# Decoder layer with Fourier-domain attention: float32r parts for the cumulative sum and the key projection, wide spectra, products in place, new engine orders

**Profiler page.** One profiled execution on the slowest core, in us unless ns is written; L12 is line 12 of the kernel. 1 busy time (PEld: TensorE's weight loads), 2 busy tenths in 40 slices (PEclk: granted clock), 3 DMA queues, 4 the chain that ended last, 5 costly groups with the idle time before them and its releaser, 6 DMA issues. The chain is left out here.

```text
span 1275.2 us, 28425 instructions
## 1 busy us (share of the span) xinstructions
PE 1141.7 (90%) x9284; PEld 913.3 (72%) x9284; DVE 1065.5 (84%) x2333; ACT 832.3 (65%) x1314; POOL 619.6 (49%) x1005
## 2 busy tenths in 40 slices
PE   3278899999999999999999999999864899999997
PEld 2266677777777777777777777776532688888886
DVE  5258999999999999999999999998621798899885
ACT  0134677777777777777777777777643566677664
POOL 1544545545555455554555545553201465655662
PEclk8689999999999999999999999999956999999999
DMA  3018556666557665566655666557503123332221
GB/s 110 30 41 181 138 122 146 148 142 154 125 143 147 140 153 126 143 147 140 152 127 143 147 141 156 126 131 148 132 14 99 52 85 96 99 98 84 89 91 42
DMA packets 135740, 150.71 MB, mean 118 GB/s; under 512 B 10113, under 2 KB 115073, under 8 KB 135681
## 3 DMA queue, kind: packets, MB, share of 16 engines
q1 hardware_dynamic: 135680, 149.96, 48.6%
HBM read 89.63 MB, written 60.29 MB: 118 GB/s over the span
## 5 line engine op out<-in xcount | busy, mean ns | idle before, releaser
L881 DVE TENSOR_REDUCE neg_max<-n_pair 128x4 f32<-128x1024 f32 x256 | 311.5, 1217 | 45.6 <-PE n_pair L652 43.2
L718 ACT ACTIVATE probs<-t_pair 128x1024 f32<-128x1024 f32 x256 | 262.3, 1024 | 54.0 <-PE t_pair L670 51.3
L554 PE MATMUL bank<-wf,hT 128*128 128x256 f32 x1152 | 173.5, 300 | 0.0
L554 PEld LDWEIGHTS bank<-wf,hT 128*128 128x128 f32 x1152 | 154.5, 193 | 2.8
L652 PE MATMUL n_pair<-k_stack,q_stack 48*128 48x256 f32 x1024 | 130.0, 332 | 22.3 <-DVE neg_max L881 22.1
L692 PE MATMUL bank<-probs,v_sb 128*32 128x256 f32 x2048 | 143.1, 399 | 0.2 <-ACT probs L718 0.2
L652 PEld LDWEIGHTS n_pair<-k_stack,q_stack 48*128 48x128 f32 x1024 | 77.4, 186 | 72.4 <-issue 37.0
L1075 POOL TENSOR_TENSOR o_sb<-q_rows,heads 128x256 f32<-128x256 f32 x64 | 47.2, 737 | 154.7 <-DVE heads L895 154.7
L789 ACT ACTIVATE spec<-bank 128x512 f32<-128x512 f32 x96 | 57.5, 599 | 91.4 <-PE bank L554 91.4
L670 PE MATMUL t_pair<-q_stack,k_stack 51*128 51x256 f32 x1024 | 107.9, 289 | 10.2 <-ACT probs L718 6.4
L1029 POOL TENSOR_TENSOR sq<-spec 128x512 f32<-128x512 f32 x96 | 102.5, 1068 | 28.2 <-ACT spec L789 26.4
(11 more groups left out here) (155 smaller groups left out, 2847.6 us busy)
## 6 DMA issues: line engine op xcount, KB each, us to landing
k_scratch<-k_parts SPq DMA_DIRECT2D x32, 512.0 KB, 2.8
q_scratch<-q_parts SPq DMA_DIRECT2D x32, 512.0 KB, 3.3
k_stack<-k_scratch SPq DMA_DIRECT2D x64, 256.0 KB, 5.2
q_stack<-q_scratch SPq DMA_DIRECT2D x64, 256.0 KB, 6.5
x_sb<-in_x SPq DMA_DIRECT2D x32, 256.0 KB, 2.8
cT<-in_ctx SPq DMA_DIRECT2D x32, 256.0 KB, 2.9
k_stack<-k_scratch SPq DMA_DIRECT2D x64, 128.0 KB, 4.1
q_stack<-q_scratch SPq DMA_DIRECT2D x64, 128.0 KB, 7.2
```

Of the source, the lines that this page charges most:

```text
L554: last = pe.matmul(bank[:, s * D:(s + 1) * D], left[:, part, c, s * P:(s + 1) * P], right[:, other, c], start=(start and s + c + part + ot ...
L718: act.activation(probs[:, 2 * (j % 4):2 * (j % 4) + 2].rearrange("p h s n -> p (h s n)"), t_pair[:], ACT.Exp, scale=SOFTMAX_SCALE).then_in ...
L881: v.tensor_reduce(neg_max[:, st.slot(off), :, 2 * j:2 * j + 2].rearrange("p s c -> p c s"), n_pair[:].rearrange("p (c s n) -> p c s n", c= ...
```

**Old kernel.**

| What | Value |
|---|---|
| Time, median of 3 runs | 1280.14 us (1278.49 to 1283.11) |
| The profiled execution's own time; its span | 1277.22 us; 1275.2 us |
| Mean granted TensorE clock | 0.956 of full speed |
| Busy share of the span: TensorE, VectorE, ScalarE, GpSimd | 90%, 84%, 65%, 49% |
| ScalarE copy of one spectrum, 128x512 (L789) | mean 0.60 us |
| GpSimd subtraction of the low query part, 128x512 (L1021) | mean 1.35 us |
| Idle time of TensorE before the cumulative sum, from 300 to 900 us | 10.1 us, 22 times, behind GpSimd's bound (L1013) |
| Idle time of TensorE before the maxima's scores, from 300 to 900 us | 11.3 us, 30 times, behind VectorE's maxima (L881) |

**Reference program.**

```python
# 1. Fourier attention on layernorm(x)
query, keys, values = (unit_projection(h @ W.T + b) for ...)   # fft, divide by |f| + 1e-8, ifft
x_k = bind(keys, values)               # product of spectra
s   = jnp.cumsum(x_k, axis=1)          # over the rows
x   = x + unbind(s, query)             # product with the conjugate spectrum
# 2. cross attention, 16 heads of 16, on layernorm(x) and ctx
Qp = Q @ Wq + bq;  Kp = K @ Wk + bk;  Vp = Kp @ Wv + bv
O  = Qh + softmax(Qh Kh^T / 4) Vh
O  = layernorm(O); O = O + gelu(O @ Wo + bo); x = x + layernorm(O)
# 3. channel mix with a shift by one row
x  = x + sigmoid(xr @ W_r.T) * (relu(xk @ W_k.T)**2 @ W_v.T)
```

**Patch.**

- The context is split into float32r parts (ScalarE copies the high part, GpSimd subtracts the low one), and the key projection is three float32r products; the same is done with `bound` for the cumulative sum, whose first two matmuls are 512 columns wide.
- The spectra of keys and values are made together, 512 columns wide, one matmul group for each half of the rows; the query spectrum stays 256 wide. Their biases move out of the loop: the transposed rows get 1 added, and the setup folds the bias, less the row sums of the weights, into the weights.
- The products of spectra write their first half, both end bins included, in place, and the second half into a smaller tile; the copies of the end bins go.
- Every engine and the queue of SyncE gets a new order in the step; the two groups of matmuls of a half of the heads stand together. `wo` is loaded in feed_forward.

```diff
-PIECES = [(0, "spec_k"), (5, "turn_o0"), (0, "spec_v"), (1, "turn_g"), (0, "spec_q"), (0, None), (1, "inverse"),
-          (5, "turn_o1"), (2, "proj_v"), (1, "proj_k"), (2, "turn_q"), (1, "turn_h2"), (0, "cumsum"), (-1, "turn_h"),
-          (3, "turn_m"), (1, "proj_q")]
+PIECES = [(5, "turn_o0"), (1, "turn_g"), (0, "spec_1"), (0, "spec_q"), (1, "inverse"), (5, "turn_o1"), (2, "proj_v"),
+          (1, "proj_k"), (2, "turn_q"), (1, "turn_h2"), (0, "cumsum"), (-1, "turn_h"), (1, "proj_q"), (3, "turn_m"),
+          (-1, "spec_0")]
...
-                elif name in ("spec_k", "spec_v", "spec_q"):
-                    i = ("spec_k", "spec_v", "spec_q").index(name)
-                    add_bias(bank, BK_F + i)
-                    pe.wait_ge(hT_lo, st.after(0))
-                    rows_times(bank, hT, w.wf[:, :, i], name)
+                elif name in ("spec_0", "spec_1"):
+                    first = int(name[-1]) * P
+                    pe.wait_ge(hT_lo, st.after(off))
+                    for c in range(DC):
+                        for part, other in ((HI, HI), (HI, LO), (LO, HI)):
+                            last = pe.matmul(bank[:], hT[:, part, c, first:first + P],
+                                             w.wf[:, other, c, 0:2].rearrange("p i n -> p (i n)"), start=(c + part + other == 0),
+                                             stop=(c == DC - 1 and part == LO), skip_group_check=True)
+                    last.then_inc(pe_done[name], 1)
...
-                    for m in range(DC):
-                        for c in range(DC):
-                            last = pe.matmul(bank[:, m * S:(m + 1) * S], w.wk[:, c, m * P:(m + 1) * P], cT[:, c],
-                                             start=(m + c == 0), stop=(c == DC - 1), skip_group_check=True)
-                    last.then_inc(pe_done[name], 1)
+                    pe.wait_ge(c_lo, st.after(off))
+                    turned_times(bank, c_parts, w.wk, name)
...
-                    pe.wait_ge(bound_done, st.after(0))
-                    pe.matmul(bank[:, 0:D], w.tri[:, 0], bound[:, 0], start=True, stop=True, skip_group_check=True)
-                    pe.matmul(bank[:, D:2 * D], w.tri[:, 1], bound[:, 0], start=False, stop=False,
-                              skip_group_check=True)
-                    pe.matmul(bank[:, D:2 * D], w.tri[:, 0], bound[:, 1], start=False, stop=True,
-                              skip_group_check=True).then_inc(pe_done[name], 1)
+                    pe.wait_ge(bound_lo, st.after(off))
+                    for part in (HI, LO):
+                        pe.matmul(bank[:], w.tri[:, 0], bound_parts[:, part].rearrange("p s n -> p (s n)"),
+                                  start=(part == HI), stop=False, skip_group_check=True)
+                    for part in (HI, LO):
+                        last = pe.matmul(bank[:, D:2 * D], w.tri[:, 1], bound_parts[:, part, 0], start=False,
+                                         stop=(part == LO), skip_group_check=True)
+                    last.then_inc(pe_done[name], 1)
...
+                act.activation(bound_parts[:, HI], bound[:], ACT.Copy).then_inc(bound_hi, 1)
...
+                act.activation(c_parts[:, HI], cT[:], ACT.Copy).then_inc(c_hi, 1)
...
-                        v.tensor_tensor(g_direct[:], sums[:], unit_q[:], ALU.mult)
...
-                        v.tensor_tensor(bins(g_sb, 0), bins(g_direct, 0), bins(g_direct, 1), ALU.add)
-                        v.tensor_tensor(bins(g_sb, 1), bins(g_cross, 1), bins(g_cross, 0), ALU.subtract)
-                        v.tensor_copy(ends(g_sb), ends(g_direct)).then_inc(g_done, 1)
+                v.tensor_tensor(g_sb[:, :, 0:P + 1], sums[:, :, 0:P + 1], unit_q[:, :, 0:P + 1], ALU.mult)
+                v.tensor_tensor(g_odd[:, :, 1:P], bins(sums, 1), bins(unit_q, 1), ALU.mult)
...
+                v.tensor_tensor(bins(g_sb, 0), bins(g_sb, 0), g_odd[:, :, 1:P], ALU.add)
+                v.tensor_tensor(bins(g_sb, 1), bins(g_cross, 1), bins(g_cross, 0), ALU.subtract).then_inc(g_done, 1)
...
+                pool.tensor_tensor(c_parts[:, LO], cT[:], c_parts[:, HI], ALU.subtract).then_inc(c_lo, 1)
...
+                pool.tensor_tensor(bound_parts[:, LO], bound[:], bound_parts[:, HI], ALU.subtract) \
+                    .then_inc(bound_lo, 1)
```

The new order of TensorE (`piece`, `max_scores(st, pair, offset)`, `exp_scores`, `attend(st, half, offset)`) and of VectorE in one step:

```diff
+                piece(st, "turn_o0")
+                max_scores(st, 2, 3)
+                exp_scores(st, 7, 5)
+                piece(st, "turn_g")
+                piece(st, "spec_1")
+                piece(st, "spec_q")
+                max_scores(st, 3, 3)
+                exp_scores(st, 0, 4)
+                attend(st, 1, 5)
+                max_scores(st, 4, 3)
+                exp_scores(st, 1, 4)
+                piece(st, "inverse")
+                exp_scores(st, 2, 4)
+                max_scores(st, 5, 3)
+                piece(st, "turn_o1")
+                piece(st, "proj_v")
+                piece(st, "proj_k")
+                exp_scores(st, 3, 4)
+                max_scores(st, 6, 3)
+                piece(st, "turn_q")
+                piece(st, "turn_h2")
+                max_scores(st, 7, 3)
+                attend(st, 0, 4)
+                max_scores(st, 0, 2)
+                exp_scores(st, 4, 4)
+                piece(st, "cumsum")
+                piece(st, "turn_h")
+                exp_scores(st, 5, 4)
+                max_scores(st, 1, 2)
+                piece(st, "proj_q")
+                exp_scores(st, 6, 4)
+                piece(st, "turn_m")
+                piece(st, "spec_0")
...
+                g_mult(st, 1)
+                g_sums(st, 1)
+                take_heads(st, 0, 5)
+                maxima(st, 2, 3)
+                x_moments(st, -1)
+                kv_mult(st, 0)
+                maxima(st, 3, 3)
+                turned_lo(st, 1, "turn_g", gT, "inverse", gT_hi, gT_lo)
+                maxima(st, 4, 3)
+                squares_added(st, 0)
+                residual(st, 1)
+                x1_moments(st, 1)
+                take_heads(st, 1, 5)
+                kv_sums(st, 0)
+                maxima(st, 5, 3)
+                normalise(st, 1, 1, x1, h2, "turn_h2", h2_done)
+                maxima(st, 6, 3)
+                k_low(st, 1)
+                maxima(st, 7, 3)
+                normalise(st, -1, 0, x_sb[:, st.slot(-1)], h_sb, "turn_h", h_done)
+                maxima(st, 0, 2)
+                turned_lo(st, 1, "turn_h2", h2T, "proj_q", h2T_hi, h2T_lo)
+                maxima(st, 1, 2)
+                h_low(st, -1)
```

More of the change, by code:

```diff
@@ L40 @@
 STACK_DMAS = 2 * len(Q_RUNS)
-NB = 5
-BK_F, BV_F, BQ_F, B_V, B_O = range(NB)
+NB = 2
+B_V, B_O = range(NB)
 PARTS_AT = (0, 32, 64)
 PAIRS = H // 2
-SLOTS = 16
 LAST_OFF = 5
@@ L252, in _ @@
                     chain(v.tensor_copy(idb_sb[:], id_sb[:]))
-                    for parts, raw in ((wq_sb, wq_raw), (wv_sb, wv_raw), (idft_sb, idft_raw)):
+                    chain(v.tensor_copy(tri_r[:], tri_sb[:]))
+                    for parts, raw in ((wq_sb, wq_raw), (wk_sb, wk_raw), (wv_sb, wv_raw), (idft_sb, idft_raw)):
                         chain(v.tensor_copy(parts[:, 0], raw[:]))
                         chain(v.tensor_tensor(parts[:, 1], raw[:], parts[:, 0], ALU.subtract))
-                    for i in range(3):
-                        v.wait_ge(setup_mm, 4 + i)
-                        chain(v.tensor_copy(full[:, BK_F + i], psum[3 + i][:, 0:D]))
                     chain(v.tensor_copy(hi[:], full[:]))
@@ L272, in decoder_kernel @@
         w.wv = wv_sb
-        w.wo = wo_sb
         w.idft = idft_sb
-        w.tri = tri_sb
+        w.tri = tri_r
+        w.one = one[:]
         w.ident = id_sb
@@ new lines, in load_x, with load_c @@
+            def load_x(st, off):
+                if not st.live(off):
+                    return
+                r = st.slot(off)
+                in_registers(sp, st.after(off, R))
+                if st.past(off, R):
+                    sp.wait_ge(x1_done, st.after(off, R))
+                sp.dma_start(x_sb[:, r], rows_of(x, st.batch(off))).then_inc(x_in[r], 16)
+            def load_c(st, off):
+                if not st.live(off):
+                    return
+                in_registers(sp, st.after(off, 1))
+                if st.past(off):
+                    sp.wait_ge(c_lo, st.after(off, 1))
+                sp.dma_start(cT[:], one_of(ctx, st.batch(off))).then_inc(c_in[st.slot(off)], 16)
@@ new lines, in stack_m, with store_x1 @@
+            def stack_m(st, off):
+                if not st.live(off):
+                    return
+                r = st.slot(off)
+                in_registers(sp, st.dma_after(off))
+                sp.wait_ge(m_out[r], st.dma_after(off))
+                rows = m_dram[r].rearrange("s (h c n) -> s c h n", c=DC, n=S)
+                for c in range(DC):
+                    sp.dma_start(q_stack[side(c, KROWS, MROWS), r].bitcast(F32), rows[:, c]).then_inc(m_in[r], 16)
+            def store_x1(st, off):
+                if not st.live(off):
```

(109 more changed lines are left out.)

812 lines of the change are left out of this document (408 added, 404 removed).

**After the run.** Change in run time: +1.4%.

The changed kernel takes 1298.55 us (median of 4 runs, 1296.43 to 1302.16), the kernel before 1281.47 us beside it. The ratio is 1.0135, with a 95% interval of 1.0108 to 1.0163: slower by 17 us. The profiled execution has a span of 1294.5 us, 19.3 more than before.

The account below looks back on a forecast made before the run. The prediction took TensorE, with VectorE right behind, to bound the attention loop; savings of 1.8 to 2.3 us and 1.26 us left both level, so 2.0 us a batch over some 31 batches, 62 us, gave 1218 us, range 1190 to 1252.

Parts of the forecast that it names:

- That TensorE and VectorE, busy 96% and 94%, bound the loop: Attention loop: TensorE 25.4 and VectorE 24.7 of 26.4 us a batch; both cut to about 23.3, batch to 24.4.
- Three biases at 0.39 us, 1.17 us a batch: TensorE in the attention loop: three of four bias matmuls go, each priced at 0.39 us, saving 1.17 us a batch.
- The wide spectra: TensorE in the attention loop: spectra at 512 columns save between nothing and 0.5 us; no profile row had that width.
- Sums 0.5 us and key projection 0.1 us saved: TensorE per batch: cumulative sum from about 1.4 to 0.9 us, key projection from 1.89 to 1.76 us.
- 0.147: TensorE: time in us taken for one float32r matmul of 256 columns; the key projection's twelve make 1.76 us.
- VectorE 1.26 us less: VectorE per batch: end-bin copies of 0.93 and 0.61 us go; two products of 0.70 each become two 0.42 halves.
- 31 batches times the saving: Whole kernel: 2.0 us less a batch over some 31 batches gives 62 us; setup and feed-forward hardly change.
- The way to slower: Chain from spectra to cumulative sum grows some 2 us, TensorE waits, kernel takes about 1296 us; chance of slower 0.08.

**Why the prediction was wrong.**

It forecast 1218 us, a range of 1190 to 1252 us, and 0.08 for slower. Measured were 1298.55 us, 17 us more than before.

**Main cause.** The changed kernel loses at its two ends and gains little between. Up to the first exponentials of the first batch, the fill of the pipeline, it takes 15.0 us longer; from batch 26 to 31, its drain, 16.4 us longer. The 26 batches between give back 12.2 us, 0.40 us a batch where 2.0 were forecast: TensorE's arithmetic got 1.48 us shorter, other pieces 0.20, but the scores took 0.85 us more in the new order and idle time 0.43.

Behind the ends stand two things. The cumulative sum in two parts puts a ScalarE copy and a GpSimd subtraction into the chain that leads from the magnitudes of the spectra to the sums, and TensorE, which works in order, waits at the sums. With every order as before, this pair of parts alone took the kernel from 1286.8 to 1376.4 us, the key projection's pair alone to 1298.5 us, both to 1402.4 us. The new orders of the change take 104 us of that back, to 1298.6 us; in its loop nobody waits for the sums. But they make the drain long: its last three steps take 64 to 68 us in all five kernels with the old orders, with and without the parts, and 75 to 79 us in all six with the new ones. Of the fill's 15 us some 9 come with the parts (the first exponentials start at 143 us without them and at 152 us with them, both in the old orders) and some 6 with the orders (158 us in the change).

Step by step:

- **That TensorE and VectorE, busy 96% and 94%, bound the loop, so that some 2 us less work on each makes each of 31 batches 2.0 us shorter: wrong.** This was the step that failed. Over 18 batches of the loop TensorE's busy time fell from 25.73 to 24.88 us a batch and VectorE's from 25.07 to 24.72, and the batch from 26.58 to 26.18 only. Less work did not even shorten it everywhere. With the key projection's parts alone, every order as before, they were busy 25.63 and 24.50 us, both less than before, and the batch took 27.29. And with one move in the changed kernel, the maxima of one pair ahead of four products on VectorE, they were busy 24.94 and 24.28 us, and the batch took 26.83. So the order of the work and the waits between engines, and not only the work on the busiest of them, set the length of a batch. That a batch is one closed chain through all engines, TensorE's in-order work and round trips over ScalarE, VectorE and GpSimd, fits this, but no run traced such a chain to its end.
- **Three biases at 0.39 us, 1.17 us a batch: the size was wrong.** Between the same neighbours the query's spectrum takes TensorE 1.73 us with its bias and 1.61 without. So a bias costs 0.12 us, three 0.37; that a group's busy time over its count is what one adds does not hold for a single matmul whose 0.39 us overlap the next ones. The wide spectra save about 0.04 us more. Together that is 0.4 us of a batch with the old orders and 0.6 in the change, not 1.2 to 1.7. The Trainium skill, Perfetto Trace Analysis, section "Identifying the Most-Contended Engine", says that the busy share of matmuls is not a good measure of how close a kernel is to its roofline, because pipelined instructions look smaller in the trace. No run here measures that distance, and this single matmul looks larger: a record of 0.39 us for 0.12 us added.
- **Sums 0.5 us and key projection 0.1 us saved: the first right, the second too small**, 0.55 and 0.35 us. A float32r matmul of the key projection adds 0.12 us from start to start, where 0.147 was reckoned.
- **VectorE 1.26 us less: wrong in what came instead.** It got 0.35 us less. The two copies (0.93 and 0.61 us) went, but they and the 1.50 us operation beside them had been slow while GpSimd was at work: of 18 copies of the first kind 17 took 1.00 us beside GpSimd's squares, and the one that met no work of GpSimd took 0.16. In the change the two cross products of keys and values fall into the time of the squares and take 1.07 and 1.22 us instead of 0.42. The contention moved to another operation. The Trainium skill, SBUF — State Buffer, section "SBUF: two separate sides", says that VectorE, in an operation with two SBUF inputs, and GpSimd, in one that reads SBUF, exclude one another at a shared port for a whole instruction. The trace agrees for the squares: the cross products take 1.26 us while the squares run from 601.16 to 604.61 us, and the maxima right behind, which read PSUM, keep their 1.21 us. It does not for GpSimd's operation on 128x2 from 600.49 us, beside which the first product takes 0.43 us.
- **31 batches times the saving: wrong at the ends.** Fill and drain were taken to shrink with the loop, and they grew by 31 us. The steady part is 26 batches long, from 143 to 836 us before, and not the whole of 60 to 900 us. TensorE's granted clock is lower in the longer ends as well; whether that is a cause of the longer steps or follows from the waits in them, no run separates.
- **The way to slower, that TensorE waits for the two new steps in each batch and 2.0 us saved turn into 0.5 us lost: a true mechanism, but not the one of the change.** With the old orders it is the 90 us of the sums' pair, 2.9 us a batch (26.88 to 29.78). That it would come to 1296 us, near the result, is chance: in the change TensorE waits for the sums in the fill only, three times.

What stays open: which pieces of the new orders make the drain long. Neither the earlier transposition of the maxima (batches 26 to 31 in 128.4 us instead of 131.2) nor the values in single groups (136.0 us) brought back the 114.8 us of before.

**What to carry to other kernels.**

Where engines work in order and wait for each other, price a change by the chain that it lengthens, not by busy time: a copy and a subtraction of some 2 us in the chain to the sums cost 90 us over 32 batches in the old orders, though they sat on engines with time to spare (GpSimd was busy half of the loop, ScalarE three quarters). Changed arithmetic and the order of the engines have to be found together: each of five single edits to the changed kernel (four moves, and the sums without parts) cost 24 to 102 us, and going back to the old orders 104. Price a lone matmul by the time to the next piece with it and without it, and not by its record. Count the fill and drain of a pipeline apart; an order that is right for full steps can stretch the part-filled ones.

**What the runs showed of the hardware.**

- A wait of TensorE cost more than itself. In the old orders with all the parts it waited 2.2 us a batch for the sums. Right behind such a wait the granted clock was 0.50 for 3.6 us, and two matmuls of 512 columns took 1.19 us instead of 0.74; the mean over the loop was 0.89, without the parts 1.00. Against the same orders without the parts the idle time of TensorE grew by 1.9 us a batch (1.33 to 3.22) and the batch by 3.8 us (26.88 to 30.72).
- A float32r matmul of 256 columns added 0.12 to 0.14 us from start to start, one of 512 columns 0.25 us (1.50 us for six), a float32 record of 256 columns 0.23 us. A bias of 512 columns had a record of 0.39 us and added 0.12. The same 64 score matmuls took 5.44 us a batch in one order and 6.29 in another, of which some 0.3 us are hidden waits.
- Beside GpSimd's squares a VectorE product of 0.42 us took up to 1.26 us. Taking 1.5 us of such slowed operations off VectorE made others slow and saved it 0.35 us a batch.
